# First pair of a conditioned MoE block: x1 summed in PSUM from x, base and mixed LoRA, and the first steps put in another order

## What was changed

For the first pair alone W0 is not made. Per item, h = A·x (with A handed in transposed) goes through PSUM and is scaled by the mix when it is copied to SBUF. Then x (by an identity matrix), base·x and B·h are summed in one PSUM group per half. The hi and lo parts of x1 are taken from PSUM by halves of 256 columns, on ScalarE and VectorE; the float32 x1 itself is written from PSUM by ScalarE. x is loaded per item, ahead of the other inputs. The order of the first pair's steps is S0 S1 R0 R1 R2 R3 S2 and then as before. The lo parts of x and of S0 move from GpSimd to VectorE, the expert choice for the other six items and the expert weights in the output (weigh) move into step S0, and 28 idle matmuls ahead of layer 0 are dropped.

```diff
+    A_STEP = 2
     X_STEP, LORA_STEP, W_STEP, L0_STEP, X1_STEP = 3, 6, 8, 11, 13
 
-    def step_of(r):
-
+    def step_of(r, first=False):
+
+        if first and r < LEAD * PER_S:
+            return LEAD + r
         return (PER_S + 1) * (r // PER_S) + 1 + r % PER_S
 
     def earlier(it):
@@ -67,6 +71,22 @@
     KINDS = []
     for j in range(CHUNKS):
         KINDS += [(True, j)] + [(False, j * PER_S + i) for i in range(PER_S)]
+
+    MIXED = LEAD + LEAD * PER_S
+    FIRST_KINDS = [(True, j) for j in range(LEAD)] + [(False, r) for r in range(LEAD * PER_S)] + KINDS[MIXED:]
+    assert len(FIRST_KINDS) == STEPS and KINDS[MIXED] == (True, LEAD) and LEAD - 1 <= QC
+
+    def kinds_of(it):
+        return FIRST_KINDS if isinstance(it, int) and it == 0 else KINDS
+
+    def parts_made_at(s):
+
+        is_shared, n = FIRST_KINDS[s]
+        if s < LEAD:
+            return [(False, s)]
+        if is_shared:
+            return [(True, n + 1)] if n + 1 < CHUNKS else []
+        return [(False, n + AHEAD)] + ([(True, LEAD)] if n == LEAD else [])
 
     ctx = ExitStack()
...
@@ -92,6 +112,13 @@
         x1_hi, x1_lo = sb("x1_hi", [P, 2 * ITEMS * IC], F32R), sb("x1_lo", [P, 2 * ITEMS * IC], F32R)
         table = sb("table", [P, 4])
 
+        aT_raw = w0[:, 1, 0:H]
+        base_hi, base_lo = w0_hi[:, 0, :], w0_lo[:, 0, :]
+        b_hi, b_lo = w0_hi[:, 1, 0:H], w0_lo[:, 1, 0:H]
+        aT_hi, aT_lo = w0_hi[:, 1, H:2 * H], w0_lo[:, 1, H:2 * H]
+        h_hi, h_lo = mixed_b_hi, mixed_b_lo
+        ident = x1_hi[:, ITEMS * IC:ITEMS * IC + P]
...
@@ -118,10 +145,17 @@
         out_ps = [bank(f"out_ps{m}") for m in range(KH)]
         l0_ps = [bank(f"l0_ps{i}") for i in range(ITEMS)]
 
+        h_ps = [gate_ps[1][:, 0:T], up_ps[1][:, 0:T]]
...
@@ -175,6 +213,10 @@
         def cols(start, n):
             return slice(start, start + n) if isinstance(start, int) else bass.ds(start, n)
 
+        def s_landing(j):
+
+            return w_raw[:, RAW - 1, (j - 1) * CW:j * CW] if 1 <= j < LEAD else s_raw[:]
...
-                    if first and r % PER_S == PER_S - 1 and 1 + r // PER_S < CHUNKS:
+                    if first and r % PER_S == PER_S - 1 and LEAD <= 1 + r // PER_S < CHUNKS:
                         load_shared(1 + r // PER_S)
 
+            load_first_x(0)
+            sp.dma_start(aT_raw.rearrange("p (k n) -> p k n", k=KH), a_T.rearrange("(k p) n -> p k n", p=P)) \
+              .then_inc(aT_loaded, 16)
             sp.dma_start(small_in[:], small).then_inc(small_loaded, 16)
-            load_x(0)
             sp.dma_start(base[:].rearrange("p (k n) -> p k n", k=KH), base_wT.rearrange("(k p) n -> p k n", p=P)) \
               .then_inc(base_loaded, 16)
-            load_shared(0)
+            load_first_x(1)
+            for j in range(LEAD):
+                load_shared(j)
             load_pair(0, first=True)
             with sp.Fori(1, PAIRS - 1) as it:
                 load_pair(it)
@@ -239,37 +291,35 @@
         def _(pool):
             nc.gpsimd.memset(table[:], 0.0).then_inc(table_set, 1)
             nc.gpsimd.memset(idle[:], 0.0).then_inc(idle_set, 1)
-            for i in range(ITEMS):
-                pool.wait_ge(x_hi_done, i + 1)
-                c = slice(i * IC, (i + 1) * IC)
-                nc.gpsimd.tensor_tensor(x_lo[:, c], x_in[:, c], x_hi[:, c].bitcast(F32), ALU.subtract) \
-                  .then_inc(x_lo_done, 1)
-            pool.wait_ge(s_hi_done, 1)
-            nc.gpsimd.tensor_tensor(s_lo[:, 0, :], s_raw[:], s_hi[:, 0, :].bitcast(F32), ALU.subtract) \
-              .then_inc(s_lo_done, 1)
+            pool.wait_ge(idle_set, 1)
+            nc.gpsimd.affine_select(ident, idle[:, 0:P], [[1, P]], ALU.not_equal, 1.0, base=0, channel_multiplier=-1) \
+              .then_inc(ident_set, 1)
 
 
         @block.scalar
         def _(act):
             def mixed_b_part(it, i):
...
@@ -277,36 +327,63 @@
                 nc.scalar.activation(x1_item(x1_hi, it, i), x1_item(x1, it, i), ACT.Copy).then_inc(x1_hi_done, 1)
 
             def shared_part(j):
-                act.wait_ge(s_loaded, 16 * (j + 1))
-                nc.scalar.activation(s_hi[:, j, :], s_raw[:], ACT.Copy).then_inc(s_hi_done, 1)
+                if j < LEAD:
+                    act.wait_ge(lead_s_loaded[j], 16)
+                else:
+                    act.wait_ge(s_loaded, 16 * (j - LEAD + 1))
+                nc.scalar.activation(s_hi[:, j, :], s_landing(j), ACT.Copy).then_inc(s_hi_done, 1)
+
+            def first_h_part(i):
+                act.wait_ge(lora_ready, i + 1)
+                nc.scalar.activation(h_hi[:, i * H:(i + 1) * H], h_ps[i], ACT.Copy, scale=mix[:, i:i + 1]) \
+                  .then_inc(mixed_b_hi_done, 1)
+
+            def first_x1_part(i, m):
+                act.wait_ge(*((l0_ready, i + 1) if m else (first_half_ready, i + 1)))
+                nc.scalar.activation(x1_chunk(x1_hi, 0, i, m), first_x1_ps[i][m], ACT.Identity, bias=bias[:, m:m + 1]) \
+                  .then_inc(x1_hi_done if m else first_half_hi_done, 1)
+
+            def first_x1_make(i):
+                for m in range(KH):
+                    act.wait_ge(*((x1_lo_done, i + 1) if m else (first_half_lo_done, i + 1)))
+                    ins = nc.scalar.activation(x1_chunk(x1, 0, i, m), first_x1_ps[i][m], ACT.Identity,
+                                               bias=bias[:, m:m + 1])
+                ins.then_inc(x1_done, 1)
 
             def quarter_part(it, r, known_free=False):
                 act.wait_ge(w_loaded[r % RAW], it * (16 * ROUTED // RAW) + 16 * (r // RAW + 1))
 
                 if r >= SPLIT:
-                    act.wait_ge(down_done, it * STEPS + (step_of(r - SPLIT) + 1))
...
@@ -319,23 +396,28 @@
 
             act.wait_ge(table_set, 1)
             nc.scalar.activation(table[:, 0:1], table[:, 1:2], ACT.Exp)
+            x_part(0, 0)
+            act.wait_ge(aT_loaded, 16)
+            nc.scalar.activation(aT_hi, aT_raw, ACT.Copy).then_inc(aT_hi_done, 1)
             act.wait_ge(small_loaded, 16)
-            nc.scalar.activation(a_hi[:], a_raw, ACT.Copy).then_inc(a_hi_done, 1)
-            act.wait_ge(mix_scaled, 1)
-            for i in range(ITEMS):
-                mixed_b_part(0, i)
-            x_part(0, 0)
+            nc.scalar.activation(b_hi, b_raw, ACT.Copy).then_inc(b_hi_done, 1)
+            act.wait_ge(base_loaded, 16)
+            nc.scalar.activation(base_hi, base[:], ACT.Copy).then_inc(w0_hi_done, ITEMS)
             act.wait_ge(routing, 2)
             nc.scalar.activation(shifted[:], shifted[:], ACT.Exp).then_inc(shifted_exp, 1)
+            act.wait_ge(mix_scaled, 1)
+            first_h_part(0)
             x_part(0, 1)
-            for i in range(ITEMS):
-                w0_part(0, i)
+            for m in range(KH):
+                first_x1_part(0, m)
+            first_h_part(1)
             shared_part(0)
             nc.scalar.activation(table[:, 2:3], table[:, 3:4], ACT.Gelu_apprx_tanh)
-            x1_part(0, 0)
-            quarter_part(0, 0, known_free=True)
-            x1_part(0, 1)
-            quarter_part(0, 1, known_free=True)
+            for m in range(KH):
+                first_x1_part(1, m)
+            shared_part(1)
+            for i in range(ITEMS):
+                first_x1_make(i)
             pair(0, first=True)
             with act.Fori(1, PAIRS - 1) as it:
...
@@ -429,7 +510,19 @@
 
             def shared_part(j):
                 dve.wait_ge(s_hi_done, j + 1)
-                lo_part(s_lo[:, j, :], s_raw[:], s_hi[:, j, :]).then_inc(s_lo_done, 1)
+                lo_part(s_lo[:, j, :], s_landing(j), s_hi[:, j, :]).then_inc(s_lo_done, 1)
+
+            def first_h_part(i):
+                dve.wait_ge(mixed_b_hi_done, i + 1)
+                c = slice(i * H, (i + 1) * H)
+                nc.vector.scalar_tensor_tensor(h_lo[:, c], h_ps[i], mix[:, i:i + 1], h_hi[:, c].bitcast(F32),
+                                               ALU.mult, ALU.subtract).then_inc(mixed_b_lo_done, 1)
+
+            def first_x1_part(i, m):
+                dve.wait_ge(*((x1_hi_done, i + 1) if m else (first_half_hi_done, i + 1)))
+                nc.vector.scalar_tensor_tensor(x1_chunk(x1_lo, 0, i, m), first_x1_ps[i][m], bias[:, m:m + 1],
+                                               x1_chunk(x1_hi, 0, i, m).bitcast(F32), ALU.add, ALU.subtract) \
+                  .then_inc(x1_lo_done if m else first_half_lo_done, 1)
 
             def quarter_part(it, r):
...
+                            else:
+                                quarter_part(0, one)
+                    elif is_shared:
+                        pass
                     elif n + AHEAD < ROUTED:
                         quarter_part(it, n + AHEAD)
                     elif not last:
                         quarter_part(it + 1, n + AHEAD - ROUTED)
                     dve.wait_ge(hid_hi_done, it * STEPS + (s + 1))
```

(182 more changed lines are left out.)

## The program it belongs to

```python
# x (8, 256, 256) float32; cond (8, 8); 8 adapters of rank 16; 8 experts and a shared MLP, I = 1024
def layer0(x, w, W_base, b_base, As, Bs):
    out = einsum('btc,oc->bto', x, W_base) + b_base
    h = einsum('btc,erc->bter', x, As)
    return out + einsum('bter,eor,be->bto', h, Bs, w) * 2.0

def layer1(x, logits, experts, shared):
    rw = softmax(logits); w, sel = top_k(rw, 2); w = w / w.sum(-1, keepdims=True)
    # out = sum over the two chosen experts of w * mlp(x), plus the shared mlp
    # mlp(x) = (gelu(x @ gate) * (x @ up)) @ down

x = x + layer0(x, cond, W_base, b_base, As, Bs)     # this sum is x1
x = x + layer1(x, cond, ...)
```

## The kernel as it stood

| | before |
|---|---|
| time, median of 3 | 430.68 us |
| time of the profiled execution | 430.8 us |
| its span in the trace | 428.8 us |
| TensorE (PE) busy | 421.5 us, 98% |
| VectorE (DVE) busy | 282.5 us, 66% |
| ScalarE (ACT) busy | 230.1 us, 54% |
| w_lo on DVE, 128x1536 | 64 times, 1753 ns |
| w_hi on ACT, 128x1536 | 64 times, 1483 ns |
| gelu on ACT; hid_hi on ACT, 128x512 | 595 ns; 632 ns |
| hid of an R step; hid_lo, both on DVE, 128x512 | 745 ns; 687 ns |
| expert weights, one load of 768 KB | 64 times, 4.4 us from issue to landing |
| stretch 14.8 to 25 us | 10.2 us, of which PE is busy 10.12 and DVE 8.93 |
| stretch 25 to 40 us | 15.0 us, of which PE is busy 15.00 and DVE 14.62 |

### One profiled run, no edit

The page is one execution under the profiler, slowest core; times in us unless marked ns, Lnnn a source line. Parts: engine busy times, 40 slices in busy tenths (PEclk is TensorE's granted clock), DMA queues, the critical chain, the costliest instruction groups (busy, mean ns, idle before and its releaser), DMA issues.

```text
span 428.8 us, 7970 instructions
## 1 busy us (share of the span) xinstructions
PE 421.5 (98%) x3082; PEld 393.8 (92%) x3082; DVE 282.5 (66%) x369; ACT 230.1 (54%) x302; POOL 4.9 (1%) x9
## 2 busy tenths in 40 slices
PE   8899999999999999999999999999999999999996
PEld 6899999999999999999999999999999999999995
DVE  6899584886667476476567847568556666665643
ACT  5686474565556445465445745356545545555441
POOL 2100000000000000000000000000000000000000
PEclk9999999999999999999999999999999999999999
DMA  4874541383444443134544323424433543332001
GB/s 155 315 249 169 186 185 50 134 311 116 174 133 145 144 147 116 65 115 149 196 148 150 120 83 139 148 75 124 144 108 140 197 147 121 106 141 76 2 0 50
DMA packets 14082, 58.72 MB, mean 137 GB/s; under 512 B 1376, under 2 KB 3680, under 8 KB 14048
## 3 DMA queue, kind: packets, MB, share of 16 engines
q1 hardware_dynamic: 14048, 58.24, 39.1%
HBM read 56.14 MB, written 2.10 MB: 136 GB/s over the span
## 4 chain that ended last, share of the span: by engine, by line
PE 97%; DVE 1%; DMA 1%; issue 0%
PE gate_ps L527 10%; PE up_ps L527 10%; PE out_ps L527 10%; PE up_ps L528 10%; PE gate_ps L528 10%; PE gate_ps L529 10%; PE up_ps L529 10%; PE out_ps L529 10%; PE out_ps L528 10%; PE l_ps L527 1%; PE l_ps L528 1%; PE l_ps L529 1%; PE out_ps L651 1%; DMA small_in<-small 1%; DVE x L421 0%; DVE y L446 0%
## 5 line engine op out<-in xcount | busy, mean ns | idle before, releaser
L388 DVE TENSOR_TENSOR w_lo<-w_raw,w_hi 128x1536 fp32r<-128x1536 f32 x64 | 112.2, 1753 | 4.8 <-ACT w_hi L290 4.7
L297 ACT ACTIVATE gelu<-gate_ps 128x512 f32<-128x512 f32 x96 | 57.1, 595 | 97.7 <-PE gate_ps L529 97.7
L290 ACT ACTIVATE w_hi<-w_raw 128x1536 fp32r<-128x1536 f32 x64 | 94.9, 1483 | 0.1
L309 ACT ACTIVATE hid_hi<-hid 128x512 fp32r<-128x512 f32 x96 | 60.6, 632 | 62.3 <-DVE hid L457 43.2
L460 DVE SCALAR_TENSOR_TENSOR hid<-gelu,route_w,up_ps 128x512 f32<-128x512 f32 x64 | 47.7, 745 | 68.4 <-PE up_ps L529 43.7
L388 DVE TENSOR_TENSOR hid_lo<-hid,hid_hi 128x512 fp32r<-128x512 f32 x96 | 66.0, 687 | 19.0 <-ACT hid_hi L309 19.0
L527 PE MATMUL gate_ps<-x_hi,w_lo 128*128 128x256 f32 x256 | 71.0, 277 | 0.0
L527 PE MATMUL out_ps<-hid_hi,w_lo 128*128 128x256 f32 x256 | 70.9, 277 | 0.0
L528 PE MATMUL gate_ps<-x_lo,w_hi 128*128 128x256 f32 x256 | 70.9, 277 | 0.0
L529 PE MATMUL gate_ps<-x_hi,w_hi 128*128 128x256 f32 x256 | 70.9, 277 | 0.0
L528 PE MATMUL up_ps<-x_lo,w_hi 128*128 128x256 f32 x256 | 70.9, 277 | 0.0
(11 more groups left out here) (78 smaller groups left out, 623.9 us busy)
## 6 DMA issues: line engine op xcount, KB each, us to landing
w_raw<-experts SPq DMA_DIRECT2D x64, 768.0 KB, 4.4
s_raw<-shared SPq DMA_DIRECT2D x8, 384.0 KB, 3.3
x_in<-x SPq DMA_DIRECT2D x4, 512.0 KB, 5.0
outT<-y SPq DMA_DIRECT2D x8, 256.0 KB, 2.7
small_in<-small SPq DMA_DIRECT2D x1, 293.0 KB, 2.9
base<-base_wT SPq DMA_DIRECT2D x1, 256.0 KB, 4.4
```

Source lines behind the costliest of these rows:

```text
L290: nc.scalar.activation(w_hi[:, r % SPLIT, :], w_raw[:, r % RAW, :], ACT.Copy).then_inc(w_hi_done, 1)
L297: nc.scalar.activation(gelu[:, s % 2, :], gate_ps[s % 2][:], ACT.Gelu_apprx_tanh) \
L309: nc.scalar.activation(hid_hi[:, s % HB, :], hid[:, s % 2, :], ACT.Copy).then_inc(hid_hi_done, 1)
L388: return nc.vector.tensor_tensor(out, value, hi.bitcast(F32), ALU.subtract)
```

## Measured

The edit hardly moved the run time (+0.37%).

With the change the kernel takes 432.51 us, the median of 8 executions (432.02 to 433.84); beside it the kernel before took 431.02 us (8 executions, 430.52 to 431.33). The ratio is 1.0037, with a 95% interval of 1.0026 to 1.0048: about 1.5 us slower. (The 430.68 us on record were the median of the first three of those executions of the kernel before.) The profiled execution took 432.4 us and its span is 430.6 us, 1.8 us more than before.

What follows compares the result with a forecast made beforehand. The prediction took TensorE, 98% busy, as the bound, so only the start and new waits could count. S0 about 2 us earlier, then waits of over 1.5 and 1.3 us, summed to +0.4 us: 431.1 us, range 429.5 to 432.8.

Steps and rivals of the forecast that it cites:

- the sum: Steps up to S2: start gains about 2 us, later waits take it back; net +0.4 us, 431.1 us.
- the class in which the point lay: Whole kernel: time within 0.2% of the kernel before, chance 0.36.
- the start of S2: TensorE, third shared chunk: both orders have done the same steps before it; forecast near 37.9 us instead of 37.48.
- w_lo of R0: VectorE, lo part of R0's weights: ready at about 20.2 us, TensorE free at 18.5, wait over 1.5 us.
- w_lo of R1: VectorE, lo part of R1's weights: ready near 25.6 us, TensorE free at 24.3, 1.3 us more wait.
- The choice of experts and the weigh: VectorE's queue, between hid_lo and w_lo of R1: 1.34 us for six items' choice, 1.07 us for weigh.
- the start of the chain: First step S0: first matmul near 13 us, end near 16 us against 17.98, about 2 us earlier.

## Afterwards

### Why the time came out in the range, and 1.4 us above the point forecast

**The main cause.** The change makes the kernel 1.5 us slower (ratio 1.0037, 1.0026 to 1.0048) because it turns the first 39 us into one chain through ScalarE and VectorE without slack, which delivers the lo parts of the weights later than TensorE wants them. TensorE waits 1.0 us for those of R0, the first quarter of an expert, 0.95 us for R1's and 0.4 us for those of S2, the third chunk of the shared MLP, where it waited for none before; it gets back 0.6 us from a faster x1. The chain starts at the load of the base weights, which lands at 6.94 us, and has the choice of experts for six items in its middle. With base loaded from ScalarE's queue, S2 started 1.12 us earlier in the trace (38.00 us for 39.12). With the choice put one step later as well it started another 0.76 us earlier, at 37.24 us, and the kernel took 430.90 us, within noise of the kernel before (ratio 1.0008, 0.9998 to 1.0017). So taking these two away takes the loss away. The waits for R0 and S2 stay even then: S0 is done at 16.28 us, 1.7 us earlier than in the kernel before, and the two waits eat 1.4 us of that. By the trace R0's comes from the place of its hi part, which ScalarE now makes behind the first GELU (17.74 us) and made ahead of it before (13.44 us). No run moved that part.

**Where the number fell.** The prediction added up +0.4 us and named 431.1 us, with a range of 429.5 to 432.8. Measured are +1.5 us. Of the 1.4 us between 431.1 and 432.51, 0.3 us come from the kernel before, which was 430.68 us when the forecast was made and 431.02 us beside the change; the other 1.1 us are an error of the sum. The range held with 0.3 us to spare, by its width and not by the sum. The outcome, slower by over 0.2%, had a chance of 0.37, against 0.36 for the class in which the point lay.

**Right: what bounds, and where to read it.** The prediction took TensorE as the bound and the start of S2 as the point where both orders have done the same steps. S2 came 1.64 us late and the span grew by 1.8 us. In all eight traces, of before, after and the six experiments, the span is S2's start plus 391.3 to 391.6 us, so behind S2 nothing changed by more than 0.3 us.

**Right: the mechanism and both large waits.** It said that VectorE's chain would set the pace, with w_lo of R0 as a first wait of over 1.5 us and w_lo of R1 as a second of 1.3 us. They were 1.0 and 0.95 us: both there, both smaller. One reason is in the sum itself, which let TensorE be free for R0 at 18.5 us, where an S0 done at 16 us and the 2.8 us of S1 give 18.8. Another is that w_lo of R0 ended 3.7 us behind the end of S0, where the sum had 4.2. The choice of experts and the weigh (the expert weights in the output) were put at 1.34 + 1.07 us from the trace of the kernel before, and took 2.29 us.

**Mis-sized: the start of the chain.** The prediction put the first matmul of S0 near 13 us, its end near 16 us, w_lo of R0 at 20.2, w_lo of R1 at 25.6 and S2 at 37.9 us. Measured were 14.14, 17.36, 21.05, 26.21 and 39.12 us. The error of over 1 us is there at the first matmul already: base was issued fourth, behind half of x, the transposed A and the small inputs, and landed at 6.94 us, and its hi part started at 7.03. The prediction gave the loads no term of their own. With base loaded from ScalarE's queue its hi part started at 5.91 us, S0 was done at 16.24 us, S2 started at 38.00 us, all but the 37.9 us forecast, and the kernel took 431.52 us. That S2 agrees so well is in part luck: the lo part of R1 was there at 25.10 us, 0.5 us sooner than forecast, and the wait for S2, which the sum didn't have, makes up for it. The Trainium skill, page "DMA: Bandwidth & Descriptors", section "Queues, rings and completion order", says that a DMA engine goes round the queue rows it has work for, packet by packet. By that a load on another queue needn't stand behind those of the first. The trace agrees in so far as base took 3.7 us from issue to landing there and 4.7 us in the one queue; but it was also issued 1.5 us earlier, ahead of all other loads, so the run doesn't show which of the two counted.

**Missing: the wait for S2.** The sum had no wait there; 0.4 us were measured. The hi part of the weights of R4, the fifth quarter, waits 2.06 us on ScalarE for the down products of R0, so VectorE sits idle for 1.40 us ahead of its lo part, and S2's lo part is queued behind it and ends at 39.02 us. The Trainium skill, page "PSUM — Partial Sum Buffer", section "Engine vs sequencer instructions", says that the queues of ScalarE and VectorE are strict FIFO; the trace agrees, with S2's lo part standing behind R4's in the order of the program. In the runs with the choice later this wait was still there, 0.27 us idle. It belongs to the new order of steps: with the old order S2 started without one.

**Not the cause.** The new order of steps, two shared chunks S0 and S1 ahead of R0, isn't at fault: with the new x1 and the old order the kernel took 435.01 us, TensorE stood still for 3.24 us ahead of R0, and then ran at the lower clock for some 3 us. By an estimate from the traces that clock is about 1.4 us of the time (from R0 to S2 it took 20.90 us, and 19.50 us in the kernel before with the same order). Nor are the four float32 copies of x1 on ScalarE more than a small part: with them behind the first GELU S2 came 0.36 us earlier, and the time, 432.36 us, can't be told from 432.51.

**What stays open.** Each share by itself rests on the traces. For base alone the kernel took 431.52 us (ratio 1.0026, 1.0013 to 1.0039), for the choice later alone, with the pause filled, 432.02 us (1.0030, 1.0019 to 1.0041); both intervals overlap the changed kernel's, and only the two together are clear of it. The choice's 0.79 us between R0 and S2, and base's 1.12 us at S2, are each from one profiled execution. The run with both also had six more idle matmuls at the start; its R0 started at 20.06 us, that of the run with base alone at 20.04 us. Two things in the chain weren't tried: the GELU table load, which ends at 14.26 us where the second item's x1 was ready by about 14 us, and R0's hi part ahead of the first GELU. Base issued first on the one queue wasn't tried either.

### What to carry to other kernels

When a start-up phase is rewritten to need less work, follow the chain of landings and of each engine's queue up to the point where the bounding engine has its stream again; the first product that is ready sooner (here 0.6 us) is worth nothing if the second and third weight tile come later. In a queue that is worked in order, work that nobody needs yet (here 2.3 us of choosing for later items) belongs behind the parts that the bounding engine takes next. Give the loads their own terms: the fourth load on one queue was the head of the whole chain. And see what a part now stands behind: R0's hi part moved from ahead of the first GELU to behind it, and its wait of 1.0 us outlived both repairs.

### What the runs showed of the hardware

The change also took away idle matmuls, and leaves TensorE a pause of 1.4 to 1.7 us in the wait for base. In the kernel with the choice one step later, whose program is the same up to there, five of ten executions had a mean granted clock of 0.996 and took 433.10 us and more, where the other five had 0.998 or more and took 431.26 to 432.15 us. The profiled one shows TensorE at 1.2 GHz from 8.30 to 11.7 us right behind such a pause. With 14 idle matmuls in the pause none of eight executions was above 432.24 us; they ran on another chip, so this fits the pause as the cause but doesn't prove it. In the run with the old order the 3.24 us of standing still ahead of R0 were followed by 1.2 GHz from about 20.9 to 24.1 us. A pause doesn't always do it: the profiled execution of the changed kernel kept a granted clock of 1.00 behind a pause of 1.42 us, the one with the x1 copies later behind 1.71 us, and the kernel before behind 1.66 us. The changed kernel had one such execution in eight (433.84 us, clock 0.995), so this isn't its 1.5 us, but it blurred the first try at the choice by more than the effect looked for.
